# Slot map of a mixture of experts: one half-precision cell row for each choice in place of two, and one copy of the token table

### What is the reference?

```python
def _L1_ffn_ref(hidden_states, gate_w, bias, Wg, Wu, Wd, Sg, Su, Sd):
    x = hidden_states.reshape(-1, orig_shape[-1])
    scores = jax.nn.sigmoid(x @ gate_w.T) + bias
    topk_w, topk_idx = jax.lax.top_k(scores, TOPK)          # TOPK = 4 of E = 16
    topk_w = topk_w / (jnp.sum(topk_w, axis=-1, keepdims=True) + 1e-20)
    cw = jnp.sum(jax.nn.one_hot(topk_idx, E, dtype=x.dtype) * topk_w[..., None], axis=1)
    g = jnp.einsum('th,eih->eti', x, Wg)
    u = jnp.einsum('th,eih->eti', x, Wu)
    z = jax.nn.silu(g) * u
    zw = z * cw.T[:, :, None]
    out = jnp.einsum('eti,ehi->th', zw, Wd)
    out = out + jax.nn.silu(x @ Sg.T) * (x @ Su.T) @ Sd.T
    return out.reshape(orig_shape)
...
x = x + jnp.tanh(g_ffn[1]) * _L1_ffn_ref(_layernorm(x, axis=-1), ...)
```

### What does the change do?

A token's number (1 to 2048) is made as one value, and the one-hot rows are half precision (float16) instead of bfloat16. Each choice then has one cell row (128 columns) instead of two; each inversion matmul has 128 columns instead of 256; the slot map takes half a bank; and `tables` copies it by one operation instead of two copies and two multiply-adds.

```diff
-        pages = sb("pages", [P, PAGES], mybir.dt.bfloat16)
-        cells = sb("cells", [P, P], mybir.dt.bfloat16)
+        pages = sb("pages", [P, PAGES], mybir.dt.float16)
+        cells = sb("cells", [P, P], mybir.dt.float16)
...
-        page_hot = sb("page_hot", [P, HOT, PAGES], mybir.dt.bfloat16)
-        cell_hot = sb("cell_hot", [P, HOT, 2, P], mybir.dt.bfloat16)
+        page_hot = sb("page_hot", [P, HOT, PAGES], mybir.dt.float16)
+        cell_hot = sb("cell_hot", [P, HOT, P], mybir.dt.float16)
...
-                G.iota(numbers_i[:, :, 0], pattern=[[0, T]], base=1, channel_multiplier=1).then_inc(lanes_made, 1)
-                G.iota(numbers_i[:, :, 1], pattern=[[1, T]], base=0, channel_multiplier=0).then_inc(lanes_made, 1)
+                G.iota(numbers_i[:, :], pattern=[[P, T]], base=1, channel_multiplier=1).then_inc(lanes_made, 1)
...
-                        pe.wait_ge(cells_hot, 3 * (m + 1))
+                        pe.wait_ge(cells_hot, 2 * (m + 1))
                         for half in range(2):
-                            last = nc.tensor.matmul(inverse_bank[:, 2 * P * half:2 * P * (half + 1)],
+                            last = nc.tensor.matmul(inverse_bank[:, P * half:P * (half + 1)],
                                                     page_hot[:, m % HOT, P * half:P * (half + 1)],
-                                                    cell_hot[:, m % HOT, :, :].rearrange("p a b -> p (a b)"),
+                                                    cell_hot[:, m % HOT, :],
                                                     start=False, stop=(m == T * TOPK - 1 and half == 1))
...
-                        for i in range(2):
-                            V.tensor_scalar(cell_hot[:, m % HOT, i, :], cells[:, :], cell[:, t, k:k + 1],
-                                            numbers[:, t, i:i + 1], ALU.is_equal, ALU.mult).then_inc(cells_hot, 1)
+                        V.tensor_scalar(cell_hot[:, m % HOT, :], cells[:, :], cell[:, t, k:k + 1],
+                                        numbers[:, t:t + 1], ALU.is_equal, ALU.mult).then_inc(cells_hot, 1)
...
-                    for half in range(2):
-                        first = 2 * P * half
-                        own.mark(V.tensor_copy(slots_of[:, half, :], inverse_bank[:, first + P:first + 2 * P]))
-                    own.wait()
-                    for half in range(2):
-                        first = 2 * P * half
-                        own.mark(V.scalar_tensor_tensor(out=slots_of[:, half, :], in0=slots_of[:, half, :], scalar=float(P),
-                                                        in1=inverse_bank[:, first:first + P], op0=ALU.mult, op1=ALU.add))
-                    own.wait()
+                    own.link(V.tensor_copy(slots_of[:, :, :], inverse_bank[:, 0:2 * P].rearrange("p (h b) -> p h b", b=P)))
```

More of the change, by code:

```diff
@@ L1363, in flamingo_program @@
         pages_i = comb[:, 3, E * E:E * E + PAGES].bitcast(i32)
-        pages = sb("pages", [P, PAGES], mybir.dt.bfloat16)
-        cells = sb("cells", [P, P], mybir.dt.bfloat16)
+        pages = sb("pages", [P, PAGES], mybir.dt.float16)
+        cells = sb("cells", [P, P], mybir.dt.float16)
         narrow = comb[0:2 * E, 7, 3 * A:3 * A + 2 * P]
         both_parts = sb("both_parts", [2 * E, E])
-        numbers_i = sb("numbers_i", [P, T, 2], i32)
-        numbers = sb("numbers", [P, T, 2])
-        page_hot = sb("page_hot", [P, HOT, PAGES], mybir.dt.bfloat16)
-        cell_hot = sb("cell_hot", [P, HOT, 2, P], mybir.dt.bfloat16)
+        numbers_i = sb("numbers_i", [P, T], i32)
+        numbers = sb("numbers", [P, T])
+        assert ROWS <= 2048
+        page_hot = sb("page_hot", [P, HOT, PAGES], mybir.dt.float16)
+        cell_hot = sb("cell_hot", [P, HOT, P], mybir.dt.float16)
         page_start = sb("page_start", [P, 2])
@@ L1682, in _ @@
                 pe.wait_ge(nothing_ready, 1)
-                nothing = cell_hot[:, 0:2, :, :].rearrange("p m a b -> p (m a b)")
-                nc.tensor.matmul(inverse_bank[:, :], nothing[:, 0:P], nothing, start=True, stop=False).then_inc(inverse_done, 1)
+                nothing = cell_hot[:, 0:2, :].rearrange("p m b -> p (m b)")
+                nc.tensor.matmul(inverse_bank[:, 0:2 * P], nothing[:, 0:P], nothing, start=True, stop=False).then_inc(inverse_done, 1)
                 SET = GROUP * TOPK
@@ L2015, in _ @@
                 own.link(V.tensor_tensor(both_parts[:, :], ident[0:2 * E, 0:E], ident[0:2 * E, E:2 * E], ALU.add))
-                V.memset(cell_hot[:, 0:2, :, :], 0.0).then_inc(nothing_ready, 1)
+                V.memset(cell_hot[:, 0:2, :], 0.0).then_inc(nothing_ready, 1)
                 own.mark(V.memset(regions[:, E:E + 1], float(E * ROWS)))
@@ L2022, in _ @@
                 norm(2)
-                dve.wait_ge(lanes_made, 7)
+                dve.wait_ge(lanes_made, 6)
                 own.link(V.tensor_copy(lane[:, :], lane_i[:, :]))
@@ L2027, in _ @@
                 own.mark(V.tensor_copy(pages[:, :], pages_i[:, :]))
-                own.mark(V.tensor_copy(numbers[:, :, :], numbers_i[:, :, :]))
+                own.mark(V.tensor_copy(numbers[:, :], numbers_i[:, :]))
                 own.link(V.tensor_copy(column[:, :], column_i[:, :]))
```

### What does the profiler show before the change?

How to read it: one execution, slowest core, us unless ns; L and a number is a source line. 1 busy time by engine, 2 the same in 40 slices (tenths; PEclk the granted TensorE clock), 3 DMA queues, 4 the chain that set the end, 5 groups by cost and what they waited for, 6 DMA issues and landing times. The chain is left out here.

```text
span 1609.1 us, 29834 instructions
## 1 busy us (share of the span) xinstructions
PE 1214.0 (75%) x8231; PEld 936.9 (58%) x8231; DVE 1053.1 (65%) x2594; ACT 682.0 (42%) x1452; POOL 773.0 (48%) x832
## 2 busy tenths in 40 slices
PE   4699888998889856400019865778799999998997
PEld 3466666666666656400019832435688778776785
DVE  7877777777777555599987798789333333332338
ACT  4677777777777622300015322110233333332331
POOL 4798999989998810000016322000254545554440
PEclk9999999999999976555559966558899999999999
DMA  7444445435454420410000000401668688999977
GB/s 243 128 151 136 152 154 161 152 124 160 148 166 141 142 82 0 179 43 0 0 0 0 0 0 0 164 22 51 252 113 235 134 255 217 268 268 284 263 164 266
DMA packets 92022, 218.02 MB, mean 135 GB/s; under 512 B 15200, under 2 KB 15456, under 8 KB 87328
## 3 DMA queue, kind: packets, MB, share of 16 engines
q1 hardware_dynamic: 73440, 172.17, 31.1%
q0 software_dynamic: 18496, 44.78, 13.9%
HBM read 125.29 MB, written 91.62 MB: 135 GB/s over the span
## 5 line engine op out<-in xcount | busy, mean ns | idle before, releaser
L1531 POOL DMA_INDIRECT xg<-normed,token_of x79 | 77.6, 983 | 255.2 <-DVEq L1966 125.2
L1984 DVE TENSOR_TENSOR xt_lo<-bank,xt_hi 128x512 fp32r<-128x512 f32 x89 | 61.5, 691 | 175.4 <-ACT xt_hi L1782 175.4
L1648 PE MATMUL bank<-ring_hi,xt_hi 128*128 (+1 forms) x356 | 150.4, 422 | 15.5 <-SPq L1467 13.8
L1538 POOL DMA_INDIRECT routed<-out_sb,comb x79 | 125.4, 1588 | 75.3 <-DMA routed<-out_sb,comb 54.7
L1088 PE MATMUL bank<-pre,y 128*128 128x128 f32 x128 | 17.9, 285 | 177.6 <-DVE y L1147 177.6
L662 DVE TENSOR_REDUCE nmax<-bank 128x1 f32<-128x512 f32 x128 | 88.1, 688 | 93.9 <-PE bank L416 93.6
L1648 PE MATMUL bank<-ring_hi,xt_lo 128*128 (+1 forms) x356 | 143.0, 402 | 0.0
L1648 PE MATMUL bank<-ring_lo,xt_hi 128*128 (+1 forms) x356 | 141.9, 398 | 0.0
L603 POOL TENSOR_TENSOR piece_lo<-piece,piece_hi 128x512 fp32r<-128x512 f32 x102 | 131.3, 1287 | 8.2
L589 POOL TENSOR_TENSOR pq_sb<-eq,rq 128x512 f32<-128x512 f32 x128 | 133.5, 1043 | 0.0
L1764 ACT ACTIVATE silu<-bank 128x256 f32<-128x256 f32 x95 | 36.5, 384 | 210.8 <-PE bank L1648 210.6
(11 more groups left out here) (338 smaller groups left out, 3551.3 us busy)
## 6 DMA issues: line engine op xcount, KB each, us to landing
ring_hi<-w_hi SPq DMA_DIRECT2D x18, 1536.0 KB, 8.3
ring_lo<-w_lo SPq DMA_DIRECT2D x18, 1536.0 KB, 13.2
w_hi<-piece_hi SPq DMA_DIRECT2D x102, 256.0 KB, 2.1
w_lo<-piece_lo SPq DMA_DIRECT2D x102, 256.0 KB, 2.4
piece<-in_wgu SPq DMA_DIRECT2D x68, 256.0 KB, 3.6
piece<-in_wd SPq DMA_DIRECT2D x34, 256.0 KB, 2.9
routed<-zeros SPq DMA_DIRECT2D x34, 256.0 KB, 3.0
comb<-routed SPq DMA_DIRECT2D x32, 256.0 KB, 5.2
```

The lines of the kernel that those rows point to most:

```text
L1531: G.indirect_dma_start(xg[:, j % 4, :], None, normed, bass.IndirectOffsetOnAxis(index, 0)).then_inc(xg_loaded[j % 4], 16)
L1538: G.indirect_dma_start(routed[a % 2], bass.IndirectOffsetOnAxis(row_to[:, a:a + 1], 0), out_sb[:, a % 3, :], None, compute_op=ALU.add).the ...
L1648: last = nc.tensor.matmul(gu_bank[n % 2][:, :].rearrange("p (r m i) -> p r m i", r=1, m=2), v[:, c, :], w[:, :, :, c, :], start=(c == 0 an ...
```

### How fast was the old version?

| what | value |
|---|---|
| median of three runs | 1610.68 us |
| the profiled execution, its own time | 1610.95 us |
| its span in the profile | 1609.1 us |
| busy share of TensorE, VectorE, ScalarE, GpSimd | 75%, 65%, 42%, 48% |
| mean granted TensorE clock | 0.864 |
| the 128 cell rows (L1873) in the trace | 33.9 us busy, 307 ns each, from 1033.5 us on |
| the 128 inversion matmuls (L1596) | 35.1 us busy, to 1115.8 us |

### What was expected?

VectorE was taken to set the pace within each marking. Gains of 10.7, 1.8 and 0.5 us made 13.0; less 1.7 for TensorE's clock, 11.3 us, so 1599.4 us, range 1595.5 to 1604.0.

### What happened to the run time?

The edit saved 0.66% of the run time.

The changed kernel took 1598.05 us (median of four runs, 1595.5 to 1602.63) and the kernel before 1609.81 us in the same comparison: a ratio of 0.9934 with a 95% interval of 0.9911 to 0.9956, so 7 to 14 us less. The profiled execution took 1602.63 us, with a span of 1600.8 us, 8.3 under the span before.

A forecast was written before the change was run, and what follows sets the result against it.

The forecast's parts named there:

- The rows' price: In the marking, one of each choice's two cell rows goes: 0.22 us each, 10.7 us for the first three groups' 48 choices.
- The first eight choices of the last group: Marked between the front tiles' matmuls, they were to save 1.8 us.
- Half precision costs the same: Assumption that half-precision rows in the marking cost what the present rows do.
- The last eight inversions: Last group's second eight choices: TensorE's 1.76 us for 16 matmuls shrinks by 0 to 0.9, say 0.5.
- The table's copy: The single copy of the table lies behind gate and up matmuls and saves nothing.
- The clock: TensorE's clock, 0.50 for most of the slot map's stage, was to take 1.7 us off the gain.
- the first gate-up group: With less TensorE work before it, the clock was to cost this group 1.2 us.
- the third group's tiles: In the third group's tail, the clock was to cost some 0.5 us.
- The strongest way to a slower kernel: Clock at half through the front tiles: some 15 us lost, 1613 us; slower given a chance of 0.02.
- The later stages: What follows the changed stage only starts earlier; no gain or loss of its own.

### Why was the prediction right?

The forecast was 1599.4 us (range 1595.5 to 1604.0), 11.3 us less than before; the kernel took 1598.05 us, 11.8 less, and 1597.49 us in a second comparison, 12.6 less.

**The main cause** is the second cell row of each choice that VectorE no longer writes. The marking of the choices is bound by VectorE, and tiles, rankings and gathers wait in line behind it. Four kernels show it (the stage is the slot map's, from the first page row to the issue of the first gather):

| cell rows for each choice | matmul columns | time | ratio to the kernel before (95%) | stage |
|---|---|---|---|---|
| 2 | 256 (the kernel before) | 1610.06 us | 1 | 98.94 us |
| 1 | 128 (the change) | 1597.49 us | 0.9921 (0.9892 to 0.9950) | 87.42 and 86.78 us (two traces) |
| 1 | 256 | 1594.84 us | 0.9908 (0.9878 to 0.9938) | 81.93 us |
| 2 | 128 | 1610.81 us | 0.9998 (0.9982 to 1.0015) | 99.63 us |

With a second row written that nothing reads, and narrow matmuls, the whole gain is gone; with one row and TensorE's columns put back, it stands. The changed kernel with the table's four operations put back took 85.65 us for the stage, so three traces with one row and 128 columns lie between 85.65 and 87.42.

**The rows' price.** The forecast took a cell row at 0.22 us and three whole markings of 16 choices at 10.7 us. In the chain of waits they took 11.25, 11.02 and 11.03 us before (from the first page row to TensorE's next work), and 7.45, 7.23 and 7.25 after: 11.4 us less. The first marking and what follows it, before and then after:

```profile
1033.05 0.29 DVE page_hot L1870
...
1044.30 0.85 PE bank L1557 x4
```

```profile
1035.07 0.28 DVE page_hot L1870
...
1042.52 0.85 PE bank L1557 x4
```

Of the 0.7 that were missed, 0.6 are the last pair of matmuls of each marking, which comes after VectorE's last row and so is on the path: 0.61 us for the pair with 256 columns, 0.39 with 128, three times 0.2. The first eight choices of the last group gave 2.0 us (5.89 to 3.90) where 1.8 were forecast.

**Half precision costs the same.** The forecast assumed it. A page row took 280 ns (median) in bfloat16 and 278 in half precision, a cell row 307 and 306. The Trainium skill, "VectorE: DVE Perf Modes", section "What auto-detection actually checks", names 16-bit tensors and their layout as conditions of the faster modes; both types have 16 bits, so by that rule the change of type is free, and the trace agrees.

**The last eight inversions.** The forecast was a gain between 0 and 0.9, say 0.5, and the stage gained 0.6. The 16 matmuls took 1.68 us before (1114.13 to 1115.81) and 0.88 after (1105.22 to 1106.10), 0.8 less, but not all of it reached the path. Before, the chain goes through them and on through TensorE; after, it leaves TensorE ahead of them and follows VectorE:

```profile
1114.29 1.76 PE bank L1596 x16
1116.05 2.74 PE bank L1648 x12
...
1125.19 0.67 PE bank L1716 x2
```

```profile
1104.00 1.39 PE bank L1677 x6
1105.41 0.75 DVE x_all L1984
...
1115.69 0.67 PE bank L1716 x2
```

From the end of the down matmuls to those of line 1716 it is 1125.19 - 1114.29 = 10.90 us before and 1115.69 - 1105.39 = 10.30 after (10.31 in the second trace), and with one row and 256 columns, where the inversions are back in the chain, 10.94. Behind that point VectorE's own work sets the time, so by this chain a still shorter inversion would have gained nothing.

**The table's copy** was said to lie behind other work and to save nothing. It was right: with the four operations put back, from the matmuls ahead of them to the first gather it took 6.79 us, against 6.80 with the one copy.

**The clock took back some 2 us.** The forecast took off 1.7: 1.2 for the first gate-up group, from two measured groups, and 0.5 for the third group's tiles, for which it gave no row. TensorE's granted clock was 0.50 (1.2 GHz) in the whole markings, before and after. In the trace of before it rose to 1.00 just behind the second marking, and early in the first gate-up group behind the third. After the change it stayed at half behind the second marking, and rose near the end of that gate-up group. A window behind the second marking, before and then after (its us, TensorE's busy us and matmuls, granted clock, DMA share, GB/s):

```profile
1072.00:1075.00 3.00, 2.38 (x18) 1.00 0.00 0
```

```profile
1069.00:1072.00 3.00, 2.32 (x11) 0.50 0.00 0
```

The gate-up group behind the third marking took 4.89 us in one trace and 4.46 in the other, against 3.45. Together with 0.8 us between the second and the third marking (13.27 and 13.29 us against 12.46) this is 1.8 to 2.3 us. With the table's four operations put back, which come later, the group took 3.75 us and the loss was 1.1, so it differs between executions, and of the kernel before there is one trace only. With two rows and narrow matmuls the group was at half clock throughout, 5.18 us, and with one row and wide matmuls it took 2.8: there the clock rose within the markings, and the stage took 81.93 us. So of what the one row alone gave the stage in that trace, 17.0 us, the narrower matmuls took back 3.7 to 5.5; whether the whole kernel's time follows is not shown, as 1594.84 and 1597.49 us lie within each other's intervals. The Trainium skill, "TensorE: Matmul & The Clock Gate", section "Back-to-back issue gap", has one matmul of N columns for every N/1.2 ns at the low clock, so 427 ns for 512 columns; the trace agrees, with 5.18 us for 12, or 432 ns each. For a matmul on its own at full clock the same section of the Trainium skill has N/2.4 + 2.5 ns, so 216 ns; the rows here show 229 in a row of twelve (2.75 us for 12), and the measurement decides.

**The strongest way to a slower kernel** named in the forecast, the clock at half through all of the front tiles for 15 us, did not come about: in the changed kernel's first trace it was 1.00 from 1105 us on up to the first gather. In no trace of a changed kernel was more than the first gate-up group and most of the third at half clock.

**The terms' sum.** By the pieces of the first trace it is 11.4 + 2.0 + 0.6 - 2.3 = 11.7, less 0.2 for the third gate-up group (4.85 us against 4.68), and the stage as a whole gave 11.5. In the second trace it is 11.4 + 2.0 + 0.6 - 1.8 and 0.1 back at that group (4.59), 12.3 by the rounded pieces, and the stage gave 12.2. In the main the mechanism of the forecast is the one that the runs show. That its sum came so close to the first result is in part luck: its gains were 1.0 too small and its loss 0.8 too small in the first trace, so that the two misses nearly cancel there; in the second the loss was as forecast, and the 1.0 shows.

**The later stages** were said only to start earlier. That holds for the medians, which fell by 11.8 and 12.6 us where the stage gave 11.5 and 12.2. But the later stages are where single executions differ: from the first gather to the end it took 477.1 us before, 478.3 and 469.9 us in two executions of the changed kernel, and 473.9 to 476.3 in one execution each of the kernels with 256 columns, with the second row, and with the table's four operations put back. TensorE's wait for weights alone was 13.8 us before and 10.6 and 7.9 in the two of the changed kernel. What makes the weights arrive sooner or later in an execution was not tried.

### What carries over to other kernels?

Where a small operation is repeated behind another engine's wait, look at which engine idles. Here TensorE idled 53 us before its inversions, always until a cell row. Cutting TensorE's columns in half was worth about 1.5 us of the stage (0.2 at each of the four waits that end in a pair of matmuls, and 0.6 at the last inversion) and cost some 2 through the clock; with two rows kept, it made the stage 0.7 longer. Cutting one VectorE operation of 0.22 us was worth 12.5, for the 56 of its 64 places that lay on the path. Take the price from the distance between starts in the timeline (0.22 us), not from the 0.31 that one operation lasts, since they overlap. And when a change gives TensorE shorter matmuls in a stage that runs at half clock, look at what stands right behind the stage: the columns saved while it waits anyway can be paid for there. Here the stage was shortest with one row and the columns left as they were.

### What was not expected?

- Matmuls that stream each cell row twice, with the second copy never read, made the stage shorter: 81.93 us against 85.65 to 87.42 in three traces with half the columns. Their markings took no longer (7.0 us for the third in both), and the granted clock came up within them (0.65, 0.68 and 0.57 on average), where with half the columns it stayed at 0.50 through all three. Over the whole kernel the difference of the two kernels of one row, 1594.84 against 1597.49 us, lies within their intervals, so it is shown for the stage alone, in one trace.
- A cell row of 128 columns with two scalars and two steps took more of VectorE's time than a page row of 256 columns with one: 0.22 to 0.23 us against 0.19 to 0.20 from start to start. So the row with half the columns was the dearer one; whether its second scalar, its second step or something else makes it so was not tried.
